# Segment-max graph kernel: the maxima of a chunk stored by one transfer in place of two

### Which function is being tuned?

```python
def _egnn_conv(x, src, dst, edge_attr, W_msg, W_edge, W_root, b):
    msg = x[src] @ W_msg + edge_attr @ W_edge
    agg = jax.ops.segment_max(msg, dst, num_segments=x.shape[0])
    agg = jnp.where(jnp.isneginf(agg), 0.0, agg)
    return agg + x @ W_root + b

h = jnp.maximum(_layernorm(x), 0.0)
c1 = jax.nn.leaky_relu(_egnn_conv(h, src, dst, edge_attr, W1_msg, W1_edge, W1_root, b1))
c2 = jax.nn.leaky_relu(_egnn_conv(c1, src, dst, edge_attr, W2_msg, W2_edge, W2_root, b2))
return x + c2
```

### Which lines change?

The chunk's 28 steps are stored by one transfer of 128 x 2,688 floats, issued when the 28th step is scanned, in place of one of 20 steps after the 20th step and one of 8 after the 28th. The counts that the waits on `maxima_stored` look for are halved with it.

```diff
-CHUNK_FIRST = 20
...
                     sp.wait_ge(hot_tile_ready, 2 * m + half + 1)
                     load_hot(bass.ds(2 * i + half + 2, 1), half)
 
-                    for first, end in ((0, CHUNK_FIRST), (CHUNK_FIRST, CHUNK)):
-                        sp.wait_ge(steps_done, CHUNK * (2 * m + half) + end)
-                        sp.dma_start(maxima_runs[:, bass.ds(((2 * i + half) * CHUNK + first) * D, (end - first) * D)],
-                                     ring_chunk(half)[:, first * D:end * D]).then_inc(maxima_stored[half], 16)
+                    sp.wait_ge(steps_done, CHUNK * (2 * m + half + 1))
+                    sp.dma_start(maxima_runs[:, bass.ds((2 * i + half) * CHUNK * D, CHUNK * D)],
+                                 ring_chunk(half)).then_inc(maxima_stored[half], 16)
                     load_edges(bass.ds(2 * i + half + 2, 1), half)
...
-                            pool.wait_ge(maxima_stored[half], 32 * m)
+                            pool.wait_ge(maxima_stored[half], 16 * m)
...
-                    pool.wait_ge(maxima_stored[half], 32 * ROUNDS * (layer + 1))
+                    pool.wait_ge(maxima_stored[half], 16 * ROUNDS * (layer + 1))
```

More of the change, by code:

```diff
@@ L353, in _ @@
             for half in range(2):
-                sp.wait_ge(maxima_stored[half], 32 * 2 * ROUNDS)
+                sp.wait_ge(maxima_stored[half], 16 * 2 * ROUNDS)
                 sp.wait_ge(meta_in[half], 16 * (2 * ROUNDS + 1))
```

### What does the profiler show before the change?

One profiled execution on the slowest core, in us unless ns is written; L12 is line 12 of the kernel. 1 busy time (PEld: TensorE's weight loads), 2 busy tenths in 40 slices (PEclk: granted clock), 3 DMA queues, 4 the chain that ended last, 5 costly groups with the idle time before them and its releaser, 6 DMA issues. The chain is left out here.

```text
span 3643.1 us, 70455 instructions
## 1 busy us (share of the span) xinstructions
PE 3383.0 (93%) x25369; PEld 2667.6 (73%) x25369; DVE 3139.5 (86%) x5385; ACT 355.4 (10%) x778; POOL 2715.0 (75%) x2888
## 2 busy tenths in 40 slices
PE   3999999999999999999589999999999999999980
PEld 3777777777777777777477777777777777777760
DVE  8998888888888888888559888888888888888882
ACT  7100000000000000000110000000000000000000
POOL 7777777777777777777667777777777777777775
PEclk8999999999999999999679999999999999999995
DMA  7333333333333333333223333333333333333333
GB/s 219 98 114 115 112 109 109 109 109 109 109 109 109 109 109 109 109 109 109 87 75 110 109 109 109 109 109 109 109 109 109 109 109 109 110 114 114 111 109 92
DMA packets 181232, 402.68 MB, mean 111 GB/s; under 512 B 70407, under 2 KB 75847, under 8 KB 180951
## 3 DMA queue, kind: packets, MB, share of 16 engines
q1 hardware_dynamic: 88598, 253.26, 18.9%
q0 software_dynamic: 92608, 149.11, 17.6%
HBM read 240.54 MB, written 161.61 MB: 110 GB/s over the span
## 5 line engine op out<-in xcount | busy, mean ns | idle before, releaser
L448 POOL DMA_INDIRECT ring<-y_table,meta_sb x2688 | 2545.9, 947 | 831.3 <-issue 818.5
L985 PE MATMUL psum<-y_parts,search_space 128*128 128x288 bf16 x22400 | 2822.3, 286 | 18.7 <-DVE search_space L736 18.7
L985 PEld LDWEIGHTS psum<-y_parts,search_space 128*128 128x128 bf16 x22400 | 2200.3, 99 | 551.8 <-DVE search_space L736 18.9
L736 DVE TENSOR_TENSOR search_space<-psum,search_space 128x6400 bf16<-128x6400 bf16 x452 | 1574.6, 3484 | 0.0
L824 DVE SCALAR_TENSOR_TENSOR ring<-ring,cut 128x96 f32<-128x96 f32 x3135 | 990.9, 316 | 60.1 <-DVE ring L824 0.2
L799 DVE TENSOR_TENSOR ring<-ring,psum 128x288 f32<-128x288 f32 (+1 forms) x784 | 387.7, 495 | 282.1 <-DMA ring<-y_table,meta_sb 223.1
L972 PE MATMUL psum<-w_edge_sb,ea 128*128 128x288 f32 (+1 forms) x1568 | 526.3, 447 | 49.5 <-DVE ring L799 41.4
L629 ACT COPY y_and_h<-psum 128x288 f32<-128x288 f32 x448 | 178.7, 399 | 3079.1 <-PE psum L985 3073.2
L972 PEld LDWEIGHTS psum<-w_edge_sb,ea 128*128 128x128 f32 x1568 | 262.2, 190 | 178.7 <-DVE ring L799 91.6
L806 DVE TENSOR_REDUCE ring<-y_and_h 128x96 f32<-128x288 f32 x448 | 213.8, 477 | 18.9 <-ACT y_and_h L629 18.6
L981 PEld LDWEIGHTS psum<-w_edge_sb,ea 128*128 128x128 f32 x896 | 170.8, 191 | 47.4
(11 more groups left out here) (83 smaller groups left out, 294.9 us busy)
## 6 DMA issues: line engine op xcount, KB each, us to landing
maxima<-ring SPq DMA_DIRECT2D x112, 960.0 KB, 3.8
ea<-ea_t SPq DMA_DIRECT2D x114, 448.0 KB, 4.2
ring<-y_table,meta_sb POOLq DMA_INDIRECT x2688, 2.4
maxima<-ring SPq DMA_DIRECT2D x112, 384.0 KB, 2.4
hot_sb<-hot_src SPq DMA_DIRECT2D x114, 256.0 KB
y_table<-y_and_h SPq DMA_DIRECT2D x20, 240.0 KB, 2.5
meta_sb<-meta SPq DMA_DIRECT2D x114, 28.5 KB
ring<-x_rows SPq DMA_DIRECT2D x2, 1200.0 KB, 8.8
```

Of the source, the lines that this page charges most:

```text
L448: pool.indirect_dma_start(out=ring_step(slot, j), out_offset=None, in_=y_table[:, :], in_offset=bass.IndirectOffsetOnAxis(ap=meta_sb[:, ha ...
L736: nc.vector.tensor_tensor(wide[:, q, :, :], hot_ids(half).bitcast(bf16)[:, q * P:(q + 1) * P].unsqueeze(1).to_broadcast((P, NODE_TILES, P) ...
L985: last = nc.tensor.matmul(hot_bank(half, q), wide[:, q, k, :], y_parts[:, k, :, :].rearrange("p s d -> p (s d)"), start=False, stop=k == N ...
```

### How long did it take before?

| | |
|---|---|
| median of 3 runs | 3645.16 us |
| profiled execution's own time, its span | 3645.05 us, 3643.1 us |
| TensorE matmul busy | 3383.0 us (93%) |
| VectorE busy | 3139.5 us (86%) |
| GpSimd busy | 2715.0 us (75%) |
| ScalarE busy | 355.4 us (10%) |
| HBM traffic | 402.68 MB, mean 111 GB/s |

### What did the forecast say?

The prediction took GpSimd's queue of row gathers to set the edge rounds' pace, unchanged, and added only the last store's longer landing at two layer ends: 3645.2 + 2 x 2.3 = about 3649.8 us, range 3646.5 to 3653.5.

### What happened to the run time?

Run time stayed within half a per cent, up by 0.25%.

The kernel after the change takes 3654.42 us (median of 12 runs, 3653.25 to 3655.81) against 3644.95 us before (12 runs, 3643.72 to 3647.47): ratio 1.0025, 95% interval [1.0017, 1.0033], so 9.5 us slower. The profiled execution took 3654.58 us, its span is 3652.6 us against 3643.1 us.

The account below looks back on a forecast made before the run.

Parts of the forecast that it names:

- Where the loss shows: At each layer's end, the patch read waits for the last store: the 2.3 us of longer landing are bare there, twice.
- The size of that term: Last store of each layer: 1,344 KB should land in about 4.7 us, 2.3 us more, twice.
- The edge rounds keep their pace: In the 112 chunks' edge rounds, GpSimd's gather queue sets the pace, 30 us a chunk; the longer landing adds nothing.
- some 25 us of slack: Edge rounds: some 25 us lie between a store and the gathers waiting for it, so 2.3 us more vanish.
- The named way to a clear slowdown: Edge rounds: 1,344 KB burst meets next chunk's loads, delays gathers VectorE needs; 0.3 us per chunk, about 3680 us; thought unlikely.
- GpSimd's queue runs on: Edge rounds: a late landing doesn't stop GpSimd's queue of gathers.
- The sum: Whole kernel: 3645.2 + 2 x 2.3 = about 3649.8 us, range 3646.5 to 3653.5.
- the store term: Layer ends: the last store's longer landing, 2.3 us, counted twice on top of 3645.2 us.

### Why was the prediction wrong?

The main cause of the 9.5 us (3644.95 to 3654.42 us) is the last store of each layer. The read of the rows to patch waits for it with nothing to hide it, and it now carries 1,344 KB in place of 384 KB after the last step. With the last chunk of each layer alone split again the kernel took 3648.22 us; with that chunk alone joined in the kernel before it took 3651.44 us. 6.2 to 6.5 of the 9.5 us are that.

- **Where the loss shows: right for two thirds of it.** The prediction put it all at the two layer ends, where the patch read waits for the last store. The time from the last step to the patch read went from 3.35 and 3.43 us to 6.34 and 6.36 us.
- **The size of that term: too small.** It was taken from the landings of the two stores before (3.8 us for 960 KB, 2.4 us for 384 KB), extended in a straight line to 4.7 us for 1,344 KB: 2.3 us more, twice, 4.7 us. Measured were 3.0 and 2.9 us at the wait, and 3.03 and 3.45 us up to the first gather of the aggregates: 6.5 us. The line holds when the same bytes are sent late in two transfers (2.4 to 2.5 us each); what it left out is that in one transfer they are slower by 0.5 us, in the last quarter of its packets, which took 728 ns in the mean against 432 ns for the others. Whether that comes from the joining itself or from the loads queued right behind isn't shown. The other 0.5 us of layer 2 came in the patch read itself, which runs beside loads of `x` (issued 0.7 us behind the read after the change, 1.5 us before it); whether these slow it was not tried.
- **"The edge rounds keep their pace": the step that failed.** They took 3.1 us more. That the store has some 25 us of slack before the gathers that wait for it was right (25.0 us in the median of the trace before, though a chunk's gathers start 5.0 us before the scan ahead of it ends and not 4): GpSimd's idle time between gathers is 831.3 us in both kernels. But the prediction took the time of a gather as fixed. It isn't: a gather takes 944 ns in the median, but all those over 964 ns have one of VectorE's scan steps (two inputs in SBUF) beside them, and there are 217 of them after, 152 before. The later landings behind the burst move VectorE against the gathers (its second add of a chunk from 3.15 to 5.2 us after the end of that group's last gather). With the stores as before and only a wait more on VectorE the gathers took 3.0 us less and the kernel 3641.33 us, so VectorE's place alone can move the gathers by as much as the loss, here the other way. By an estimate from the trace before (the mean lengthening of a gather for each moment at which a scan step starts against it), the places that the scan steps have after the change account for 2.7 of the 3.1 us, and after it the gathers with a store's packets but no scan step beside them take 943.8 ns in the mean, those with neither 943.5 ns. No run shows it by itself: the same wait with the joined store put VectorE at yet another place (3662.62 us).
- **The named way to a clear slowdown** (late gathers, 0.3 us on each chunk, about 3680 us) didn't come. Gathers did land late (the last one of group 1 in 5.97 us from its start in place of 3.96 us, in the median), and VectorE's wait for the gathers of group 1 grew from 0.62 to 2.37 us a chunk, but the wait at group 5 fell from 1.51 to 0.15 us: it had waited there anyway. GpSimd's queue runs on, as predicted.
- **The sum.** With the store term at its measured 6.5 us the sum would have been 3645.2 + 6.5 = 3651.7 us, inside the range of 3646.5 to 3653.5; with the gathers' 3.1 us beside it, it is 3654.8 us. Either miss alone would have left the time inside the range; both together put the measured 3654.42 us 0.9 us above it.

The Trainium skill's page "DMA: Bandwidth & Descriptors", section "Anatomy of one DMA", gives a transfer of GpSimd's path as about 2.0 us plus its bytes over 436 GB/s. By that the 960 KB more would cost 2.25 us, an estimate from that page; the stores here are issued by SyncE and not by GpSimd. The two stores sent late (2.4 us) come near it; the joined store (3.0 us) doesn't, and the measurement decides.

The Trainium skill's page "SBUF — State Buffer", section "Who interferes with whom", says that a VectorE instruction with two SBUF inputs contends with a GpSimd instruction that reads SBUF. The traces agree that only gathers beside a scan step are long (152 of 2,688 over 964 ns before, 217 after, none without a step beside it); but the lengthening is 20 to 100 ns and hangs on the moment of the start, less than the 316 ns of a scan step.

### What carries over to other kernels?

Splitting a store isn't only about the number of transfers: what counts most is how many bytes are left to send when the last producer is done and somebody waits, here 3.4, 5.1 and 6.3 us for 384, 960 and 1,344 KB. Joining is cheap while later work hides it (3.1 us over the 112 chunks here, against 6.5 us at two layer ends), so look first at the end of the loop, and keep a small last piece there. And when an engine's queue is the pace, don't take its instructions' time as a constant: in this kernel 3 us hung on where another engine's work falls against them.

### What did the runs show of the hardware that was not expected?

- A packet of 10,752 bytes from SBUF to HBM took 431 ns in the median but 506 ns in the mean: the last quarter of a store's packets took 728 ns in the mean, the others 432 ns. Packets of 7,680 bytes took 307 ns and of 3,072 bytes 131 ns in the mean in the kernel before. With 960 KB stored last and the loads right behind, the last 16 packets of 7,680 bytes took 552 ns.
- An indirect gather of 128 rows took 944 ns and grew to at most 1,062 ns, and almost only when a scan step of VectorE started 0.08 to 0.20 us before it or 0.2 to 0.3 us into it; where a step started in the gather's first 0.2 us, the mean stayed at 944 to 947 ns. Only 152 of the 283 gathers with a start in those two windows were over 964 ns in the kernel before.
- One extra wait on VectorE, with nothing else changed, made the kernel 4.5 us faster (3641.33 us against 3645.8 us of the kernel before on the same chip, ratio 0.9986 [0.9977, 0.9996]).
